# V of four heads in one 512-column product, Q and K one head at a time, and the first butterflies moved to the slots of V

### What does this kernel compute?

```
xn = layernorm(x)                                  # x: 2 x 4096 x 2048
h  = rmsnorm(xn) * norm_w
Q, K, V = lora(h, wq), lora(h, wk), lora(h, wv)    # W.T plus rank 16, 16 heads of 128
attn = softmax(rope(Q) rope(K).T / sqrt(128)), causal, window of 512
a  = xn + lora(attn V, wo)
t  = fwht(xn * SU_ug) / 64                         # Walsh-Hadamard over 2048
u  = silu(t W_gate.T * ...) * (t W_up.T * ...)     # 8192 wide
f  = (fwht(u * SU_dp) / 64) W_down.T * ...
out = x + a + f
```

### What was edited?

A V unit is now four heads and one chunk of 128 tokens, 17 products of 512 columns; K and Q are ordered head by head, and the buffers of Q, K and V become rings of three and six heads. V's weights come as two halves of the rows (`va`, `vb`), 1 MB each. In the start stage all 12 V units of the first four heads run, with 3 K units and 1 Q unit, in place of 6 V, 6 K and 4 Q units. Input tiles have 7 places, not 8. The products of the first transform come in batches of up to 6, not 4. The butterflies go to the slots 17, 19, ... 31 (one pair each) and 33 to 44 (two pairs each); before, two pairs went to each of 16 slots.

```diff
-    put(5, ("s1", 0, 0, 0), ("k", 0, 0, 0))
-    put(6, ("k", 0, 1, 0))
-    put(7, ("v", 0, 0, 0))
-    put(8, ("v", 0, 1, 0))
-    put(9, ("s1", 0, 1, 0), ("k", 0, 0, 1))
-    put(10, ("k", 0, 1, 1))
-    put(11, ("v", 0, 2, 0), ("v", 0, 3, 0))
-    put(12, ("q", 0, 0, 0), ("q", 0, 1, 0))
-    put(13, ("s1", 0, 2, 0), ("k", 0, 0, 2), ("k", 0, 1, 2), ("v", 0, 4, 0), ("v", 0, 5, 0),
-        ("q", 0, 0, 1), ("q", 0, 1, 1))
-    for g in range(1, 8):
-        units += [("k", g, hh, s) for hh in range(2) for s in range(3)]
-        units += [("v", g, c, 0) for c in range(6)]
-        units += [("q", g, hh, s) for hh in range(2) for s in range(2)]
+    put(5, ("s1", 0, 0, 0), ("v", 0, 0, 0))
+    put(6, ("v", 0, 1, 0))
+    put(7, ("v", 0, 2, 0))
+    put(8, ("v", 0, 3, 0), ("k", 0, 0, 0))
+    put(9, ("s1", 0, 1, 0), ("v", 0, 4, 0))
+    put(10, ("v", 0, 5, 0), ("v", 0, 6, 0))
+    put(11, ("v", 0, 7, 0), ("k", 0, 0, 1))
+    put(12, ("q", 0, 0, 0))
+    put(13, ("s1", 0, 2, 0), ("k", 0, 0, 2), ("v", 0, 8, 0), ("v", 0, 9, 0), ("v", 0, 10, 0), ("v", 0, 11, 0))
+    units += [("q", 0, 0, 1)]
+    for hd in range(1, 16):
+        if hd % 4 == 0:
+            units += [("v", hd // 4, c, 0) for c in range(12)]
+        units += [("k", hd, 0, 0), ("k", hd, 0, 1), ("q", hd, 0, 0), ("k", hd, 0, 2), ("q", hd, 0, 1)]
...
-    slots = [16 * g + j for g in (1, 2) for j in (3, 6, 7, 8, 9, 10, 11, 14)]
+    slots = [17 + 2 * n for n in range(8)] + [33 + n // 2 for n in range(24)]
...
-    return [(slots[n // 2], a, b, (0, 1)) for n, (a, b) in enumerate(pairs)]
+    return [(slots[n], a, b, (0, 1)) for n, (a, b) in enumerate(pairs)]
...
-        XPLACE = [0, 1, 2, 3, 4, 5, 6, 7, 4, 5, 6, 4]
+        XPLACE = [0, 1, 2, 3, 4, 5, 6, 4, 5, 6, 4, 5]
...
-        for u, cnt in zip(AFTER[12] + AFTER[13], (4, 4, 2, 4, 4, 4, 4, 3, 3)):
+        for u, cnt in zip(AFTER[12] + AFTER[13], (4, 2, 5, 5, 5, 5, 6)):
...
-        WL = [(kind, g) for g in range(8) for kind in "kvq"]
+        WL = [("va", 0), ("vb", 0), ("k", 0), ("q", 0)]
+        for p in range(4):
+            WL += [("k", 2 * p + 1), ("q", 2 * p + 1)]
+            if p < 3:
+                WL += [("va", p + 1), ("vb", p + 1), ("k", 2 * p + 2), ("q", 2 * p + 2)]
...
                 if n == 0:
                     gp.wait_ge(d_x[3], 16)
-                if n == 1:
+                if n == 2:
                     gp.wait_ge(d_x[5], 16)
-                if n == 2:
-                    gp.wait_ge(v_bn, 32)
-                    gp.wait_ge(a_xn, 8)
                 if n == 3:
-                    gp.wait_ge(a_xn, NTILE)
+                    gp.wait_ge(v_bn, 40)
+                    gp.wait_ge(a_xn, 10)
...
                 if kind == "v":
-                    lo, hi = 34 * part // parts, 34 * (part + 1) // parts
-                    for e in range(lo, hi):
-                        half, f = e // 17, e % 17
-                        chunk = 2 * a + half
-                        dst = bank(bk, half * 256, half * 256 + 256)
+
+                    places = [WN["va", g] % 4, WN["vb", g] % 4]
+                    if part == 0:
+                        t.wait_ge(v_hev, 2 * a + 2)
+                    for f in range(lo, hi):
+                        if f in (0, 8):
+                            weights(("va" if f == 0 else "vb", g))
                         if f < 16:
-                            t.matmul(dst, h_tile(f, chunk * 128, 128), wslot(s, f * 256, f * 256 + 256),
+                            t.matmul(bank(bk), h_tile(f, a * 128, 128),
+                                     wslot(places[f // 8], f % 8 * 512, f % 8 * 512 + 512),
                                      start=(f == 0), stop=False)
                             continue
```

More of the change, by code:

```diff
@@ L290, in h_tile, with q_buf, k_buf, v_buf @@
             return big[:, f * 1536 + c0: f * 1536 + c0 + w]
[L292 to L299, removed]
+        def q_buf(hd, c0, w):
+            return at((64512, 69632, 71680)[hd % 3] + 2 * c0, w)
+        def k_buf(hd, c0, w):
+            if hd % 3 == 2:
+                return loraA_s[:, c0:c0 + w]
+            return at((61440, 66560)[hd % 3] + 2 * c0, w)
+        VPLACE = (49152, 52224, 55296, 58368, 73728, 76800)
+        def v_buf(hd, chunk):
+            return at(VPLACE[hd % 6] + chunk * 256, 128)
+        def v_out(p, chunk):
+            parts = [(0, 4)] if p in (0, 3) else [(0, 2), (2, 2)]
+            return [(j * 128, n, at(VPLACE[(4 * p + j) % 6], n * 1536).rearrange("p (h t) -> p h t", h=n)
+                     [:, :, chunk * 128:chunk * 128 + 128]) for j, n in parts]
         cos_s = at(81920, 3072).bitcast(F32)
         sin_s = at(88064, 3072).bitcast(F32)
-        XPLACE = [0, 1, 2, 3, 4, 5, 6, 7, 4, 5, 6, 4]
+        XPLACE = [0, 1, 2, 3, 4, 5, 6, 4, 5, 6, 4, 5]
         xplaces = ([at(98304 + 8192 * n, 4096).bitcast(F32) for n in range(4)]
                    + [at(65536, 4096).bitcast(F32), at(73728, 4096).bitcast(F32),
-                      rw[:, 12288:16384].bitcast(F32), rw[:, 8192:12288].bitcast(F32)])
+                      rw[:, 12288:16384].bitcast(F32)])
         xstage = [xplaces[p] for p in XPLACE]
@@ L313, in ao_tile @@
             return at((94208 if hd < 2 else 90112) + hd * 2048 + 2 * c0, w)
-        lbo_s = at(49152, 2048)
+        lbo_s = at(66560, 2048)
         s1o_s = at(53248, 1024)
-        hx_s = at(55296, 4096)
+        hx_s = [at(73728, 2048), at(49152, 2048)]
         OSTAGE = ([122880, 126976] + [4096 * t for t in range(6)]
@@ L406, in unit_tile, with v_count @@
         def unit_tile(u):
-            kind, g, a, b = u
+            kind, hd, _, b = u
             if kind == "k":
-                return k_buf(g, a, b * 512, 512), b * 512
-            return q_buf(g, a, b * 512, 512), 512 + b * 512
+                return k_buf(hd, b * 512, 512), b * 512
+            return q_buf(hd, b * 512, 512), 512 + b * 512
         def item(i):
-            return i // 16, i % 16 // 8, i % 8
+            return i // 8, i % 8
         def qk_need(i):
-            g, hh, qt = item(i)
-            us = [("q", g, hh, qt // 4)] + [("k", g, hh, s) for s in range(qt // 4, (qt * 128 + 639) // 512 + 1)]
+            hd, qt = item(i)
+            us = [("q", hd, 0, qt // 4)] + [("k", hd, 0, sg) for sg in range(qt // 4, (qt * 128 + 639) // 512 + 1)]
             return max(CNT[u] for u in us) + 1
+        def v_count(p, chunk):
+            return sum(len(v_out(pp, c)) for pp in range(p + 1) for c in range(12) if (pp, c) <= (p, chunk))
         def v_need(i):
-            g, hh, qt = item(i)
-            return max(2 * CNT["v", g, c // 2, 0] + c % 2 + 1 for c in range(qt, qt + 5))
-        WL = [(kind, g) for g in range(8) for kind in "kvq"]
+            hd, qt = item(i)
+            return v_count(hd // 4, qt + 4)
+        WL = [("va", 0), ("vb", 0), ("k", 0), ("q", 0)]
[3 more added lines that the diff above has]
+                WL += [("va", p + 1), ("vb", p + 1), ("k", 2 * p + 2), ("q", 2 * p + 2)]
         WL += [("o", c) for c in range(8)]
@@ L431, in build_nc @@
         WN = {w: n for n, w in enumerate(WL)}
-        WSRC = {"q": wqT_d, "k": wkT_d, "v": wvT_d, "o": woT_d, "u": wupT_d, "g": wgT_d, "d": wdT_d}
+        WSRC = {"q": wqT_d, "k": wkT_d, "va": wvT_d[0:512], "vb": wvT_d[512:1024], "o": woT_d, "u": wupT_d, "g": wgT_d, "d": wdT_d}
         def consumed(w):
@@ L437, in consumed @@
             if kind == "k":
-                return t_un, IDX["k", g, 1, 2] + 1
-            if kind == "v":
-                return t_un, IDX["v", g, 5, 0] + 1
+                return t_un, IDX["k", 2 * g + 1, 0, 2] + 1
+            if kind in ("va", "vb"):
+                return t_un, IDX["v", g, 11, 0] + 1
             if kind == "q":
-                return t_un, IDX["q", g, 1, 1] + 1
+                return t_un, IDX["q", 2 * g + 1, 0, 1] + 1
             if kind == "o":
@@ L459, in prog_sync @@
             for i in range(NTILE):
-                if i >= 8:
+                if i >= 7:
                     last = max(j for j in range(i) if XPLACE[j] == XPLACE[i])
@@ L555, in prog_gpsimd @@
                     gp.dma_start(out=lbo_s[0:16, :], in_=loraB_d[:, 6144:8192]).then_inc(d_lbo, 16)
-                    gp.dma_start(out=hx_s, in_=woX_d).then_inc(d_hx, 16)
+                    for hd in range(2):
+                        gp.dma_start(out=hx_s[hd], in_=woX_d[:, hd * 2048:(hd + 1) * 2048]).then_inc(d_hx, 16)
         def prog_tensor(t):
@@ L576, in bank_free @@
                 elif u[0] == "v":
-                    t.wait_ge(a_vev, 2 * CNT[u] + 2)
+                    t.wait_ge(a_vev, v_count(u[1], u[2]))
                 else:
@@ L595, in unit @@
                     return
[L596 to L599, removed]
+                lo, hi = 17 * part // parts, 17 * (part + 1) // parts
                 if kind == "v":
-                    lo, hi = 34 * part // parts, 34 * (part + 1) // parts
-                    for e in range(lo, hi):
-                        half, f = e // 17, e % 17
```

(58 more changed lines are left out.)

### What does the profiler show before the change?

How to read it: one execution, slowest core, us unless ns; L and a number is a source line. 1 busy time by engine, 2 the same in 40 slices (tenths; PEclk the granted TensorE clock), 3 DMA queues, 4 the chain that set the end, 5 groups by cost and what they waited for, 6 DMA issues and landing times.

```text
span 2191.8 us, 32750 instructions; the slowest of 8 cores (2172.4 to 2191.8 us)
## 1 busy us (share of the span) xinstructions
PE 2120.1 (97%) x11672; PEld 1081.8 (49%) x11672; DVE 856.1 (39%) x1753; ACT 574.8 (26%) x953; POOL 77.0 (4%) x148
## 2 busy tenths in 40 slices
PE   3799999999999999999999999999999899999999
PEld 2556656765674334444444444444444344444444
DVE  7757775456554310122242224432412595020202
ACT  4655566566666201111111111111111100000000
POOL 1000000000000000000000000000000000000000
PEclk9999999999999899999999999999999999999999
DMA  9432253222228644333333333333333544646461
GB/s 257 105 66 40 48 128 58 40 40 48 48 35 187 178 129 93 77 77 77 77 77 77 77 70 69 69 69 73 77 77 77 122 90 89 139 88 140 91 136 49
DMA packets 41179, 195.33 MB, mean 89 GB/s; under 512 B 4864, under 2 KB 5376, under 8 KB 23872
## 3 DMA queue, kind: packets, MB, share of 16 engines
q0 software_dynamic: 18992, 134.95, 33.8%
q1 hardware_dynamic: 22032, 58.29, 7.8%
HBM read 307.18 MB, written 20.97 MB: 150 GB/s over the span
## 4 chain that ended last, share of the span: by engine, by line
PE 91%; DVE 3%; issue 2%; DMA 2%; ACT 1%; DVEq 0%; SPq 0%; ACTq 0%
PE pU L819 20%; PE pL L819 13%; PE pU L623 12%; PE pM L819 7%; PE pU L607 6%; PE pU L843 5%; PE pU L683 4%; PE pN L843 4%; PE pL L843 4%; PE pU L854 2%; PE pM L843 2%; DMA big<-xs 2%; PE pN L666 1%; PE pM L652 1%; PE pN L854 1%
## 5 line engine op out<-in xcount | busy, mean ns | idle before, releaser
L819 PE MATMUL pU<-rx,rw 128*128 128x512 bf16 x2064 | 458.5, 380 | 4.7 <-DMA rx<-x1scr 4.7
L819 PEld LDWEIGHTS pU<-rx,rw 128*128 128x128 bf16 x2064 | 202.3, 98 | 250.1 <-issue 8.2
L623 PE MATMUL pU<-big,rw 128*128 128x512 bf16 x1280 | 311.7, 379 | 0.0
L819 PE MATMUL pL<-rx,rw 128*128 128x512 bf16 x1360 | 303.8, 379 | 0.0
L1033 DVE SCALAR_TENSOR_TENSOR big<-pU,wscup_su,gring 128x512 bf16<-128x512 f32 x86 | 64.6, 751 | 436.4 <-ACT gring L1176 419.9
L819 PEld LDWEIGHTS pL<-rx,rw 128*128 128x128 bf16 x1360 | 133.1, 98 | 160.5
L607 PE MATMUL pU<-rw,big 128*128 128x256 bf16 x1536 | 195.9, 274 | 0.0
L623 PEld LDWEIGHTS pU<-big,rw 128*128 128x128 bf16 x1280 | 116.3, 98 | 110.3 <-issue 1.3
L964 DVE CUSTOM_DVE_ANT_0 pL<-pL,rx 128x640 f32<-128x640 f32 x128 | 106.5, 832 | 140.0 <-PE pL L642 139.9
L607 PEld LDWEIGHTS pU<-rw,big 128*128 128x128 bf16 x1536 | 145.6, 98 | 21.0 <-issue 0.8
L843 PE MATMUL pU<-rw,big 128*128 128x512 bf16 x552 | 150.3, 381 | 3.0 <-DVE big L1019 3.0
(11 more groups left out here) (179 smaller groups left out, 1969.7 us busy)
## 6 DMA issues: line engine op xcount, KB each, us to landing
rw<-wupT POOLq DMA_DIRECT2D x32, 1024.0 KB, 8.3
rw<-wgT POOLq DMA_DIRECT2D x32, 1024.0 KB, 9.9
rw<-wdT POOLq DMA_DIRECT2D x32, 1024.0 KB, 9.1
big<-xs SPq DMA_DIRECT2D x9, 1024.0 KB, 14.2
rw<-wkT POOLq DMA_DIRECT2D x8, 1024.0 KB, 10.4
rw<-wvT POOLq DMA_DIRECT2D x8, 1024.0 KB, 10.4
rw<-wqT POOLq DMA_DIRECT2D x8, 1024.0 KB, 10.3
big<-xs SPq DMA_DIRECT2D x16, 512.0 KB, 24.2
```

Source lines behind the costliest of these rows:

```text
L623: t.matmul(bank(bk), wslot(s, f * 256 + a * 128, f * 256 + a * 128 + 128), h_tile(f, hc, 512), start=(f == 0), stop=False)
L819: mm = t.matmul(bank(r % 6), wslot(s, c0, c0 + 128), x1_tile(f, half * 512, 512), start=(f == 0), stop=(f == 15))
```

### How fast was the old version?

| what | before |
|---|---|
| measured time, median of three | 2191.0 us (lowest 2189.36) |
| profiled execution | 2193.38 us, span 2191.8 us |
| spans of the eight cores | 2172.4 to 2191.8 us |
| PE busy | 2120.1 us (97%) |
| DVE, ACT busy | 856.1 us, 574.8 us |
| PE busy from 0 to 100 us | 54.7 us |
| PE busy from 100 to 300 us | 194.4 us |
| chain that ended last | PE 91%, DVE 3%, issue 2%, DMA 2%, ACT 1% |
| one butterfly operation on DVE between 110 and 330 us | 684 ns |

### Did it help?

Run time went up by 0.83%.

Over 20 executions of each kernel the changed one took 2213.7 us at the median and the one before 2191.8 us; the ratio is 1.0083, with a 95% interval of 1.0061 to 1.0105. It is slower by 0.8%, and outside the range of the prediction. (Executions in which one die ran over 1% longer than the other at a lower clock are left out of the ratio.) The changed kernel's executions in the ratio fall in two groups: three of 14 took 2194 to 2195 us, and eleven took 2209.8 to 2218.1 us, each with cores 2 and 3, or 6 and 7, or both pairs, at a mean granted clock of 0.975 to 0.984 where the others have 0.988 to 0.998. Of the kernel before, one of 17 took 2214 us (the record doesn't have its cores); the rest took 2188 to 2195 us.

A forecast was written before the change was run, and what follows sets the result against it. PE was taken to set the time where the change acts. From 2191.0 us: -2 (wider V products), -7 (faster tiles), +2 (start-stage costs), +1.5 (butterflies) gave 2185.5 us; predicted 2185 us, range 2175 to 2195.

The forecast's parts named there:

- The start stage was forecast to gain 5 us: Start stage: about 7 us gained from PE's waits for normalized tiles, against 2 us of new costs.
- the 7 us for tiles that follow faster once DVE has no rope to do: Start stage: ACT alone finishes V units, so tiles follow faster; about 7 of 10.4 us of PE waits saved.
- 2 us for three things: Start stage: tile 7's delayed load, one more megabyte of weights, transform batches of five and six; 2 us lost together.
- The rival that the prediction named: Start stage: tiles 7 to 11 arrive late, 2 us each, giving 2197 us; no chance of its own given.
- A V slot went from 4.54 to 4.50 us as computed: Slots: 512-column V products save 0.04 us in each of 42 later and 6 early units, 2 us in all.
- Twelve V slots with two pairs of butterflies were to lose 6 us: Slots: each of twelve takes 0.5 us extra, about 6 us; before, about 4.6 us was lost, so 1.5 us is added.
- the reason given, that a V slot lacks the rope that fills DVE's wait: V slots with two butterfly pairs: no rope fills DVE's wait for the exponential, 0.5 us above an undisturbed V slot.
- 1.5 lost on butterflies: Slots: twelve V slots with two pairs lose about 6 us, against about 4.6 us before; 1.5 us added.

### Why was the prediction wrong, and where it was right?

- **The measured slowdown of 0.8% is a lowered clock of PE on some of the cores, mostly two; the prediction put this term at nothing.** It took PE's clock in both kernels as the same. In a profiled execution of the changed kernel that took 2215.4 us, cores 6 and 7 held a granted clock of 0.81 from about 74 us, in the start stage, to about 234 us, fourteen slots on; core 5 had 1.00 in the slots of that stretch. A slot took 5.45 us there and not 4.50, the first scores stood at 163.2 us and not at 151 to 155, the last at 745.0 us and not at 720 to 724. Behind them the two groups of cores run alike, and the delay remains to the end. All four executions on that chip were like that (2207.1 to 2215.4 us, ratio 1.0088), and none of six of the kernel before on the same chip (2187.5 to 2193.3 us), while on two other chips none of 13 of the changed kernel had cores at the lower mean clock (2188.6 to 2195.0 us; on one of them the ratio was 1.0014, with 1.0003 to 1.0025). The range of 2175 to 2195 us held what the kernel does without the stretch, and missed the time that it takes on a chip that shows it.
- **What starts the stretch is not settled.** It isn't the size of V's products: with V cut back to 256 columns the same chip gave 2210.6 to 2215.1 us, and 0.80 to 0.81 from 76 to 234 us on cores 6 and 7. The clock fell at 74 us, 9 us after a wait of 5 us for tile 7 and just after it had come back to full; but cores 0 to 5 did the same work behind the same wait in that execution and kept the full clock, so what one core does isn't enough to explain it. What does differ is how much the cores work together: from 66 to 84 us each core of the changed kernel kept PE busy for 14.1 to 16.8 us in the profiles without the stretch, of the kernel before for 6.9 to 9.8 us. That this is the cause isn't shown. With the first K unit two tiles later and the transform in batches of four (11.8 to 13.2 us) two of ten executions in one session still took 2209.8 and 2211.3 us, with cores 0 and 1 at 0.977 to 0.980, and with the eighth place for tiles on top one of seven took 2210.9 us. Neither variant met the chip on which every execution had the stretch. That V units stand where K units stood is a rival just as open.
- **The start stage was forecast to gain 5 us, and lost 3.6 (148.8 to 152.4 us to the first scores), of which the first slot, 4.00 us and not 5.56, gave 1.6 back.** The step that failed here was the 7 us for tiles that follow faster once DVE has no rope to do. DVE was indeed free, and waited 8.25 us for tile 7 and not 2.00: its load was issued at 38.5 us and not at 12.8, since it now needs the place of tile 4, and took 18.9 us. That price was in the forecast as part of 2 us for three things. With the units reordered and the first transform in batches of four the first scores stood at 148.3 and 149.8 us in two profiles against 151.7 on the same chip; on another chip the eighth place, given back on top of that, brought them from 150.0 to 143.3 us, and the kernel to a ratio of 0.9952 to the one before. 143.3 us is 5.5 us earlier than the 148.8 of the kernel before (profiled on another chip): the gain was there to be had, and the lost place and the order of the units took more than all of it. The rival that the prediction named, input tiles 7 to 11 arriving late by 2 us each, was right only for tile 7: DVE waited for no load of tiles 8 to 11.
- **A wait inside the new order was overlooked.** The second unit behind tile 9 needs the bank of a V unit that ACT evicts only after it has scaled tile 10. It cost 3.95 us, and PE then ran the unit at the low clock in part (6.04 us and not 3.62, granted clock 0.60 from 93 to 99 us).
- **The slots were forecast well in size, in part by luck.** A V slot went from 4.54 to 4.50 us as computed, and with 256 columns put back it took 4.54 again. Twelve V slots with two pairs of butterflies were to lose 6 us; 5.7 were lost, but 1.5 of them in three slots with K or Q units, while the first V slots with two pairs lost nothing. So the reason given, that a V slot lacks the rope that fills DVE's wait, covers 4.2 us. In all, first to last scores went from 571.9 to 568.9 us; of these 3 us the prediction had counted 0.2 (1.7 gained for 42 units, 1.5 lost on butterflies), 1.6 are the first slot, and the rest was not taken apart.

### What carries over to other kernels?

Before work is moved off a busy engine in a load stage, see what that engine will wait for next: here freeing DVE uncovered a load that the same change had put 26 us later, and giving its place back brought the first scores 6.7 us forward, where the new shape of the products is worth 0.04 us for each of 48 units. When a kernel that fills PE on all cores comes out slower by 1% than its profile explains, compare the granted clock core by core in the executions, on more than one chip, and look for a profile of an execution that shows it; the first profile may be one that doesn't.

### What did the runs show of the hardware?

- TensorE's granted clock has a level besides 1.2 and 2.4 GHz: 0.81 of full, held for 160 us on cores 6 and 7 while cores 4 and 5 of the same die stood at 1.00 in the slots (150 to 234 us). A run of 16 products of 512 columns took 4.37 us at it, 3.62 us at full clock. The Trainium skill, page "TensorE: Matmul & The Clock Gate", section Part 1, tells of a peak-current limit that holds a whole die at 13/16 of the clock (81.2%) while dense work on three or more of its cores lasts. The level agrees with this trace. That a whole die is held doesn't, in this profile (an execution of the kernel before of 2616.4 us had cores 0 to 3 all at a mean of 0.812 to 0.816), nor that it lasts as long as the load: it ended at 234 us, amid slots that kept PE busy for 82.84 of 84 us before and 63.92 of 66 us after.
- It depends on the chip too, and not on the kernel alone: the same program gave 2207.1 to 2215.4 us on one chip and 2189.6 to 2195.0 us on another.
- Waits of 4 to 6 us can cost PE more than their length: the first unit behind a wait of 3.95 us ran in part at the low clock, in 6.04 us and not 3.62, and the transposes behind a wait of 6.03 us took 1.86 us and not 1.05. It isn't so each time: on core 5 of another execution the unit behind a wait of 3.94 us took 3.61 us.
